# Four-tile transfers, direct border rows and a later scatter in the passes of a graph network kernel

## What was changed

Node Gram stage: own-row gathers and record scatters alternate, and the stores of own rows are spread over all groups. Passes: in passes two and three own rows come four tiles a transfer (4 x 1,112 bytes of each partition), and passes one and two store so; the slots of `hist` are renumbered for it (`slots`, `ubase4`). Pass one still loads own rows tile by tile. `ty` becomes `ty0` (unscaled) and `ty1` (scaled), with twelve buffers each, but four for `ty0` in pass three. Border rows go from `ty0` straight to `fr` and `lr` on the chip. In pass three a scatter stands six tiles behind its gather. `EI` is 49.

```diff
@@ node Gram stage, sync queue
-                            while kept < ET - OWN_RANK and kept < 2 * g - 4:
+                            while kept < ET - OWN_RANK and kept * GROUPS < (ET - OWN_RANK) * g - 6 * GROUPS:
@@ node Gram stage, GpSimd
-                        for u in range(ET - OWN_RANK):
-                            if u >= R7:
-                                pool.wait_ge(own_put[u % R7], 16 * (u // R7))
-                            pool.indirect_dma_start(xo[:, u % R7, :], None, d["x"], ...
-                        run_beside(pool, records, 0, REC_GRAM)
+                        records.begin(pool)
+                        for u in range(REC_GRAM):
+                            if u < ET - OWN_RANK:
+                                if u >= R7:
+                                    pool.wait_ge(own_put[u % R7], 16 * (u // R7))
+                                pool.indirect_dma_start(xo[:, u % R7, :], None, d["x"], ...
+                            records.pool(pool, u)
@@ a_pass
+            GB, RT, R0 = (2, 12, 4) if k == 3 else (3, 12, 12)
+            XD = W1 if k == 1 else XH
+            by_four = "(g p q) f -> g p (q f)"
...
-                xd = tmp("xd", [P, R7, W1])
+                xd = tmp("xd", [P, 4 * GB, XD])
...
-                ty = tmp("ty", [P, R7, 2, XH])
+                if k == 3:
+                    ty0, ty1 = tmp("ty0", [P, R0, XW]), tmp("ty1", [P, RT, XH])
+                else:
+                    both = tmp("ty", [P, 2, RT, XH])
+                    ty0, ty1 = both[:, 0], both[:, 1]
@@ a_pass, GpSimd
-                            if k == 3 and u >= 3:
-                                scatter(u - 3)
+                            if k == 3 and u >= 6:
+                                scatter(u - 6)
@@ a_pass, sync queue
-                        for u in range(ET):
-                            r = u % R7
-                            if u >= R7:
-                                sp.wait_ge(t_ready, u - R7 + 1)
-                            sp.dma_start(xd[:, r, 0:F if k == 1 else W1], prev[u]).then_inc(self_in[r], 16)
-                            if k < 3 and u >= 3:
-                                store(u - 3)
+                        def store(g):
+                            b = g % GB
+                            sp.wait_ge(yt_ready, 4 * g + 4)
+                            sp.wait_ge(side_ready, 4 * g + 4)
+                            sp.dma_start(dest[g], ty1[:, 4 * b:4 * b + 4, :].rearrange("p q f -> p (q f)")).then_inc(stored[b], 16)
+
+                        def load(g):
+                            b = g % GB
+                            if g >= GB:
+                                sp.wait_ge(t_ready, 4 * (g - GB) + 4)
+                            if k == 1:
+                                for q in range(4):
+                                    sp.dma_start(xd[:, 4 * b + q, 0:F], prev[4 * g + q]).then_inc(self_in[b], 16)
+                            else:
+                                sp.dma_start(xd[:, 4 * b:4 * b + 4, :].rearrange("p q f -> p (q f)"), prev[g]).then_inc(self_in[b], 16)
+
+                        for g in range(GB - 1):
+                            load(g)
+                        for g in range(EI):
+                            if g + GB - 1 < EI:
+                                load(g + GB - 1)
+                            if k < 3 and g >= 1:
+                                store(g - 1)
                             if k == 3:
-                                later_keys(u)
-                                later_rows(u)
-                                norm_loads(u)
+                                for u in range(4 * g, 4 * g + 4):
+                                    later_keys(u)
+                                    later_rows(u)
+                                    norm_loads(u)
...
-                        for x, t in ((0, fr), (1, lr)):
-                            sp.dma_start(t[:], edges[x, :, 0:W1].rearrange("(h p) f -> p h f", h=2)).then_inc(s_in, 16)
@@ a_pass, ScalarE
-                            act.dma_start(edges[0, u:u + 1, 0:W1], ty[0:1, r, 0, 0:W1]).then_inc(rows_out[r], 16)
-                            act.dma_start(edges[1, u:u + 1, 0:W1], ty[P - 1:P, r, 0, 0:W1]).then_inc(rows_out[r], 16)
+                            act.dma_start(fr[q:q + 1, b, :], ty0[0:1, u % R0, 0:W1]).then_inc(rows_out[u % R0], 16)
+                            act.dma_start(lr[q:q + 1, b, :], ty0[P - 1:P, u % R0, 0:W1]).then_inc(rows_out[u % R0], 16)
```

More of the change, by code:

```diff
@@ L488, in _ @@
                     def _(sp):
-                        for t, x in ((slots, "slots"), (tm, "tm"), (pi2, "pi2"), (ubase, "ubase")):
+                        for t, x in ((slots, "slots"), (tm, "tm"), (pi2, "pi2"), (ubase, "ubase4")):
                             sp.dma_start(t[:], d[x]).then_inc(loaded, 16)
@@ L759, in a_pass @@
             W1 = F + 1
-            prev = (xown if k == 1 else hist[NPAD + (k - 2) * NSLOT:NPAD + (k - 1) * NSLOT, 0:W1]).rearrange("(u p) f -> u p f", p=P)
-            dest = None if k == 3 else hist[NPAD + (k - 1) * NSLOT:NPAD + k * NSLOT, :].rearrange("(u p) f -> u p f", p=P)
+            GB, RT, R0 = (2, 12, 4) if k == 3 else (3, 12, 12)
+            XD = W1 if k == 1 else XH
+            by_four = "(g p q) f -> g p (q f)"
+            if k == 1:
+                prev = xown.rearrange("(u p) f -> u p f", p=P)
+            else:
+                prev = hist[NPAD + (k - 2) * NSLOT:NPAD + (k - 1) * NSLOT, :].rearrange(by_four, p=P, q=4)
+            dest = None if k == 3 else hist[NPAD + (k - 1) * NSLOT:NPAD + k * NSLOT, :].rearrange(by_four, p=P, q=4)
             scale, s_scale = (dinvrep, sdinv) if k == 3 else (dinv2rep, sdinv2)
-            n7 = ET // R7
+            READY = (3 if k > 1 else 4) + (RT if k == 3 else 0)
             with ExitStack() as c2:
@@ L783, in a_pass @@
                 gram_done, keep_done, out = s("gram"), s("keep"), s("out")
-                got, self_in, stored, rows_out = [sems(f"a{k}_{x}", R7) for x in ("got", "self", "st", "fl")]
+                got, self_in = sems(f"a{k}_got", R7), sems(f"a{k}_self", GB)
+                stored, rows_out = sems(f"a{k}_st", RT if k == 3 else GB), sems(f"a{k}_fl", R0)
                 if k == 3:
@@ L789, in a_pass @@
                     rowb, turned = tmp("rowb", [P, 2, C, P]), tmp("turned", [ET // 2, 2, P])
-                    lc, lt = tmp("lc", [1, ET]), tmp("lt", [1, ET])
-                    tm, pi2, ubase = tmp("tm", [H2, 2, ET]), tmp("pi2", [P, 2]), tmp("ubase", [H2, 2])
+                    lc, lt = tslot[0:1, :], w23[0:1, :]
+                    tm, pi2, ubase = nonU[0:H2, :].rearrange("p (h u) -> p h u", h=2), tmp("pi2", [P, 2]), tmp("ubase", [H2, 2])
                     colk, scol, sslf, sfar = tmp("colk", [H2, 4]), tmp("scol", [H2, 4]), tmp("sslf", [H2, 2]), tmp("sfar", [H2, 2])
@@ L806, in a_pass @@
                 t0 = tmp("t0", [P, ET]) if k == 1 else None
-                s_own, s_in, s_sum, s_y, s_put, chain = s("s_own"), s("s_in"), s("s_sum"), s("s_y"), s("s_put"), s("chain")
+                s_own, s_sum, s_y, s_put, chain = s("s_own"), s("s_sum"), s("s_y"), s("s_put"), s("chain")
                 with nc.Block() as block:
@@ L811, in _ @@
                         top = pool.to_reg(rows - 1)
-                        pool.wait_ge(init, 11 if k == 3 else 4)
+                        pool.wait_ge(init, READY)
                         if k == 1:
@@ L822, in scatter @@
                             pool.wait_ge(parted, u + 1)
-                            pool.indirect_dma_start(hist[0:NPAD, :], bass.IndirectOffsetOnAxis(ap=sidx[:, u:u + 1], axis=0), ty[:, u % R7, 1, :], None,
-                                                    bounds_check=node_top, oob_is_err=False).then_inc(stored[u % R7], 16)
+                            pool.indirect_dma_start(hist[0:NPAD, :], bass.IndirectOffsetOnAxis(ap=sidx[:, u:u + 1], axis=0), ty1[:, u % RT, :], None,
+                                                    bounds_check=node_top, oob_is_err=False).then_inc(stored[u % RT], 16)
                         for u in range(ET):
@@ L833, in _ @@
                                 records.pool(pool, REC_GRAM + u // 2)
-                            if k == 3 and u >= 3:
-                                scatter(u - 3)
+                            if k == 3 and u >= 6:
+                                scatter(u - 6)
                         if k == 3:
-                            for u in range(ET - 3, ET):
+                            for u in range(ET - 6, ET):
                                 scatter(u)
@@ L840, in _ @@
                         pool.wait_ge(s_y, 5 if k == 3 else 4)
-                        for r in range(R7):
-                            pool.wait_ge(stored[r], 16 * n7)
+                        for b in range(RT if k == 3 else GB):
+                            pool.wait_ge(stored[b], 16 * (len(range(b, ET, RT)) if k == 3 else len(range(b, EI, GB))))
                         for h in range(2):
```

(85 more changed lines are left out.)

16 lines of the change are left out of this document (5 added, 11 removed).

## The computation

```python
# layer 0: three graph convolutions, each with a batch norm, self loops included
def _gcn_conv(h, W, b, src, dst, norm):
    h = h @ W
    msg = h[src] * norm[:, None]
    return jax.ops.segment_sum(msg, dst, num_segments=N) + b
def _bn(h, gamma, beta):
    m, v = jnp.mean(h, axis=0), jnp.var(h, axis=0)
    return (h - m) * jax.lax.rsqrt(v + EPS) * gamma + beta
norm = dinv[src] * dinv[dst]            # dinv = degree ** -0.5
for k in (1, 2, 3):
    h = _bn(_gcn_conv(h, W[k], b[k], src, dst, norm), g[k], be[k])
x = _layernorm(x + h)
# layer 1: three hops over the weighted edges, then four products
def spmm(v):
    return jax.ops.segment_sum(edge_val[:, None] * v[edge_col], edge_row, num_segments=n)
X = jnp.stack([x, spmm(x), spmm(spmm(x)), spmm(spmm(spmm(x)))], axis=2)
x = _layernorm(x + jnp.einsum('nik,iok->no', X, weight))
```

## The kernel as it stood

| what | value |
|---|---|
| median of 3 runs | 4427.27 us (4418.64 to 4428.98) |
| the profiled execution's own time | 4424.34 us |
| its span | 4422.6 us |
| busy: TensorE, VectorE | 3480.5 us (79%), 2339.9 us (53%) |
| busy: ScalarE, GpSimd | 1987.3 us (45%), 2402.3 us (54%) |
| mean granted clock | 0.927 |
| DMA | 961.69 MB, mean 217 GB/s |

### One profiled run, no edit

The page is one execution under the profiler, slowest core; times in us unless marked ns, Lnnn a source line. Parts: engine busy times, 40 slices in busy tenths (PEclk is TensorE's granted clock), DMA queues, the critical chain, the costliest instruction groups (busy, mean ns, idle before and its releaser), DMA issues. The chain is left out here.

```text
span 4422.6 us, 73698 instructions
## 1 busy us (share of the span) xinstructions
PE 3480.5 (79%) x16570; PEld 2698.2 (61%) x16570; DVE 2339.9 (53%) x11049; ACT 1987.3 (45%) x5298; POOL 2402.3 (54%) x2373
## 2 busy tenths in 40 slices
PE   3777666748867775677657999989979979999998
PEld 2233355636645564555536777767768868888887
DVE  4888600015553344555446777777768844444443
ACT  0055434424423342222215666668869944444443
POOL 0776544776647774767730000045546647777776
PEclk9899999979979997777768999999989989999999
DMA  4033799959968795656526888889979964444443
GB/s 129 9 44 101 225 390 396 328 160 275 272 180 212 209 267 154 170 153 170 156 58 230 285 282 282 280 299 400 394 272 383 383 213 137 140 138 137 139 139 106
DMA packets 563794, 961.69 MB, mean 217 GB/s; under 512 B 109922, under 2 KB 400145, under 8 KB 563467
## 3 DMA queue, kind: packets, MB, share of 16 engines
q1 hardware_dynamic: 453706, 734.36, 50.2%
q0 software_dynamic: 107424, 222.66, 17.4%
q10 hardware_dynamic: 2352, 1.21, 0.1%
HBM read 603.21 MB, written 401.26 MB: 227 GB/s over the span
## 5 line engine op out<-in xcount | busy, mean ns | idle before, releaser
L1216 PE MATMUL a_ps<-a_xs,a_mw 128*128 128x257 f32 x1176 | 445.3, 466 | 340.4 <-issue 154.2
L1794 POOL DMA_INDIRECT h_xs<-z_rows,other x196 | 195.7, 999 | 758.9 <-DVE h_xs L2005 633.7
L1937 PE MATMUL h_pz<-l1w,h_xT 128*128 128x256 f32 x2352 | 555.3, 386 | 17.3 <-issue 1.5
L746 PEld LDWEIGHTS a_pg<-a_ty 128*128 128x128 f32 x2352 | 502.4, 215 | 97.4 <-ACT a_ty L923 1.1
L746 PE MATMUL a_pg<-a_ty 128*128 128x260 f32 (+1 forms) x2352 | 549.5, 361 | 0.7 <-ACT a_ty L923 0.7
L1937 PEld LDWEIGHTS h_pz<-l1w,h_xT 128*128 128x128 f32 x2352 | 431.6, 190 | 108.8 <-issue 57.9
L1794 POOL DMA_INDIRECT h_xs<-hop,idxh x392 | 397.1, 1013 | 169.6 <-PE h_ps L1956 90.8
L830 POOL DMA_INDIRECT a_xs<-l_rows,idx x392 | 406.7, 1038 | 149.8 <-issue 103.2
L1216 PEld LDWEIGHTS a_ps<-a_xs,a_mw 128*128 128x128 f32 x1176 | 203.3, 216 | 411.7 <-issue 189.5
L1492 PE MATMUL z_pz<-hmap,z_xT 128*128 128x256 f32 x1568 | 419.5, 390 | 26.6 <-ACT z_xT L1542 26.0
L1714 PE MATMUL n_pz<-l1w,n_zT 128*128 128x256 f32 x1568 | 404.9, 381 | 0.0
(11 more groups left out here) (457 smaller groups left out, 7723.0 us busy)
## 6 DMA issues: line engine op xcount, KB each, us to landing
g_xr<-in_xw SPq DMA_DIRECT2D x98, 556.0 KB
l_rows<-g_xr SPq DMA_DIRECT2D x98, 556.0 KB
l_rows<-a_ty SPq DMA_DIRECT2D x392, 139.0 KB
z_hin<-l_rows SPq DMA_DIRECT2D x98, 556.0 KB
z_rows<-z_o SPq DMA_DIRECT2D x98, 520.0 KB
n_zin<-z_rows SPq DMA_DIRECT2D x98, 520.0 KB
a_xd<-l_rows SPq DMA_DIRECT2D x392, 128.5 KB
z_xin<-in_x SPq DMA_DIRECT2D x98, 512.0 KB
```

The costliest lines, as they stand in the source:

```text
L746: last = pe.matmul(pg[k][:, P * k:XW], t[:, P * k:P * k + P], y[:, P * k:XW], start=False, stop=False)
L1216: pe.matmul(ps[u % NPS][:, 0:W1], mw[:, u % RING, :], xs[:, r, 0:W1], start=True, stop=True).then_inc(ps_ready, 1)
L1794: pool.indirect_dma_start(xs[:, r, :], None, table_of, bass.IndirectOffsetOnAxis(ap=idx[:, u:u + 1], axis=0), bounds_check=top, oob_is_err ...
L1937: last = pe.matmul(pz[u % 2][:], xT[:, r, c, :], kept_w[1 + c // 2][:, c % 2, :], start=(c == 0), stop=(c == 5))
```

## A guess before measuring

The prediction took the passes to be bound by GpSimd's issues or by DMA, with an uncovered scatter tail behind the Gram stage. Gains of 18 + 20 + 8 + 28 = 74 us gave 4427 - 74 = 4353 us, range 4310 to 4395.

## On the chip

Run time went down by 2.3%.

The kernel takes 4320.11 us after the change (median of 4 runs, 4317.2 to 4324.31) against 4425.56 us before it (4 runs, 4418.64 to 4428.98): a ratio of 0.9768, 95% interval 0.9755 to 0.9781, or 105 us less. The forecast was 4353 us with a range of 4310 to 4395.

The account below looks back on a forecast made before the run.

Parts of the forecast that it names:

- four gains summed to 74: Whole kernel: 18 us in the Gram stage, 20 in pass one, 8 in pass two, 28 in pass three.
- a cost that was put at nothing: Passes: border rows no longer going through memory end beside a longer vector chain, so nothing was counted for them.
- a 28 us tail: Node Gram stage: interleaving scatters with gathers removes the scatters left after the last matmul, about 28 us.
- 10 us back: Gram loop: short of DMA at share 0.94, so 30 more small scatters inside may cost some 10 us.
- a DMA share of 0.91 as a shortage: Pass one: with DMA share 0.91, GpSimd waits 58.0 us in 250 us for a free buffer; larger stores ease DMA.
- 20 us from stores of 4,448 bytes a partition: Pass one: larger stores replace 1,112-byte ones and recover a third of what the waits allow, 20 us less.
- GpSimd's 58.0 us for a free buffer: Pass one: GpSimd's buffer wait in 250 us, from which the forecast took its 20 us gain.
- 8 us were forecast: Pass two: GpSimd waits only 15.8 us in 320 us, capping the gain from easier loads and stores; 8 us less.
- 28 us were forecast from a wait of 29.0 us: Pass three: three tiles more distance absorb scatters' waits for the vector engine to split values; 28 us less.
- a shorter look-ahead of the sync queue that stalls the vector engine: Pass three rival: four tiles ahead, not six; 3 us stalls at 28 chunks give 4440 us; slower overall: 0.03.

## Looking back

### Why the prediction came close, and where its steps failed

The direction and the range held: 4320 us was measured where 4353 was forecast, a gain of 105 us where four gains summed to 74. That the sum came this near is in part luck: in pass one a cause that was not seen and a cost that was put at nothing partly cancelled, and in pass three a gain twice as large as forecast stood against a loss.

**The main cause.** The change saves waiting and not work, in pass three (35.5 us), in pass one (31.1 us) and behind the Gram stage (27.1 us); pass two adds 10.2 us. In pass three the distance of the scatter is the cause: put back from six tiles to three in the changed kernel, the pass grows from 516.0 to 576.1 us. In pass one the cause is that the loads of own rows no longer stand close behind stores that wait: moved three tiles ahead in the kernel before, with nothing else changed, they bring the pass from 300.2 to 256.8 us. (The reverse, the changed kernel with late loads, was not run.) Behind the Gram stage it is the order of gathers and scatters: undone, the time between the last matmul and pass one goes from 13.5 back to 40.9 us.

**The Gram stage's tail: right mechanism, mis-sized.** The forecast took off a 28 us tail and gave 10 us back for scatters that would load a busy DMA. The tail was worth 27.1 us and no loss shows: the last matmul came at 926.9 us before and 926.7 us after. Over all profiled runs it came at 916.4 to 926.7 us with the new order (five runs) and at 919.8 to 926.9 us with the old (four). Although the DMA share beside the loop was 0.94, 130 scatters of 16-byte records, spread over it, did not visibly lengthen it.

**Pass one: wrong mechanism, and two omissions that partly cancelled.** The forecast read a DMA share of 0.91 as a shortage, and expected 20 us from stores of 4,448 bytes a partition in place of 1,112. With four single-tile stores in the changed kernel, the pass took 262.8 us against 269.1 with the large ones; there the direct border rows set the pace and may hide a small effect. Without them, small stores and seven buffers with early loads took 256.8 us, and large stores with twelve buffers 252.9 and 256.0 us: size and buffers together bring at most 4 us, in all three cases at 1.29 to 1.31 us a gather, GpSimd's pace. Twelve buffers alone in the kernel before brought nothing (301.9 us against 300.2). The pass was held up by the arrival of own rows. Each load was issued when the tile four before it was scaled, about 5 us ahead of its use, since it stood in the sync queue behind a store that waited. In its four-tile form the changed queue issues loads nine to twelve tiles ahead as a by-product. The sign was in the trace: the sum sat idle for 50.4 us in 250 with "issue" as the reason, which was passed over in favour of GpSimd's 58.0 us for a free buffer. That wait was mostly a consequence: it fell to 14.7 us when the own rows were loaded early. When the loads came early, the DMA engines moved 320 GB/s in the same small packets (270 before).

The Trainium skill, page "Perfetto Trace Analysis", section "DMA Optimizations", says that batching small transfers into larger ones can improve throughput greatly when a kernel is bound by DMA. By that rule the large stores would have been the gain. The measurements above, 256.8 us with small stores against 252.9 and 256.0 us with large ones and more buffers, show that it hardly bears on this pass, which was short of look-ahead and not of bandwidth.

**The border rows: counted as nothing, in truth a cost.** The forecast saw rightly that the reload at a pass's end lay beside a longer vector chain. With the reload back in the changed kernel the gaps behind passes one and two are 40.1 and 36.8 us, no longer than without it (43.4 and 40.7). What the forecast missed is what the new route asks of the scalar queue. A transfer of one 1,028-byte row takes that queue 0.57 us to issue when it goes to the chip's own memory and 0.20 to 0.26 us when it goes to the array in main memory, and there are two a tile. In pass one this makes a cycle of 1.34 us a tile (median), hence 263 of its 269.1 us; with the old route in the changed kernel the pass took 252.9 us, and the kernel 4290.23 us, faster by 0.4% in the ratios (0.9726 against 0.9768). The scalar queue also ended passes one and two late: VectorE waited 4.5 us for its last small copy each time (0.9 us before the change), and the gaps behind them grew by 4.2 and 3.4 us.

```profile
DVE sides L1128 <- ACT sides L933: 4.5, 1, 4.5
```

(a wait of the changed kernel, at 1210 to 1262 us.) The Trainium skill, page "Perfetto Trace Analysis", section "What "DMA-bound" means", names among the kinds of DMA bound an issuing engine's sequencer track that is solid with DMA slices. The trace comes near that for the scalar queue in pass one, with two slices of 0.57 us in each 1.34 us.

**Pass two: right bound, wrong cause.** GpSimd issues three instructions for two tiles over most of it at 1.31 us each, so little could be won; 8 us were forecast and 10.2 came. The forecast gave them to larger loads and stores. But with loads three tiles earlier alone, all transfers small as before, the kernel before gained the same 10.3 us, and four small stores in the changed kernel left the pass at 343.0 us (344.7). It was the order of the queue here too.

**Pass three: right mechanism, mis-sized.** 28 us were forecast from a wait of 29.0 us in 480 us. Over the whole pass the scatters had waited 39.9 us, of which 8.2 remain, and the pass got 35.5 us shorter. It now runs at 516.0 / 392 = 1.32 us an instruction, GpSimd's own pace. But 35.5 us is the difference of two larger terms. The three tiles of distance are worth 60.1 us in the changed kernel, and at distance three that kernel needs 576.1 us where the kernel before needed 551.5: something in the change costs 24.6 us, which the larger distance hides. The forecast had feared such a cost, by a shorter look-ahead of the sync queue that stalls the vector engine; no run shows whether it is that. It is not the border rows, which leave it when they go by memory (572.9 us); whether the four-tile loads or the four buffers of unscaled sums cause it stays open.

### What to carry to other kernels

The sync queue here issued its loads and stores in the order of its program. A load behind a store that waited was as late as the store, and twelve buffers in place of seven did not change that: ask for each load what stands in front of it. An idle time before an instruction for which the profile names no releaser, and which recurs every tile, deserves the first look; test it by moving the issue alone. When a transfer is moved to another destination, read what its issue costs the queue that issues it, and multiply by the tiles. And before a part is priced by undoing it, ask what sets the pace in that kernel: against a queue that is already full, a real effect of a few microseconds would not show.

### What the hardware showed that was not expected

- Issuing a 1,028-byte transfer of one row from the scalar queue took 0.57 us when the target was a row on the chip, and 0.20 us (first row of a tile) or 0.26 us (last row) when it was in main memory; each is a median over 588 issues.
- A DMA share of 0.91 with 270 GB/s was no ceiling: the same packets ran at 1.01 and 320 GB/s once they were issued earlier.
- Larger packets (4,448 bytes for 1,112) in a third of pass one's traffic brought at most 4 us, together with twelve buffers for seven (256.8 us against 252.9 and 256.0).
